# Routing tables of a mixture-of-experts kernel: the chain cut into pieces between steps, some operands in PSUM, and another order of the first loads

## The chip, the cores and the metric

The kernel runs on one core of a Trainium2 chip. The metric is device microseconds of one execution; the median of three timed runs of the kernel before is 277.56 us. Engines: PE multiplies matrices, DVE and ACT work elementwise out of SBUF and PSUM, POOL works on SBUF alone, SP issues transfers.

## The reference

The input x has 128 batch rows of 32 positions and 128 features. Two layers follow, each added to its input.

```python
# layer 0: the two best of eight experts for each batch row, and one shared expert
rw = softmax(cond_8);  w, sel = top_k(rw, 2);  w = w / w.sum(-1)
dense_w = zeros(B, E).at[row, sel].add(w)
for e in experts:
    out += dense_w[:, e] * (gelu(x @ gate_e) * (x @ up_e)) @ down_e
out += (gelu(x @ shared_gate) * (x @ shared_up)) @ shared_down
x = x + out
# layer 1: base product and low-rank parts, weighted by cond_8 for each row
x = x + x @ W_base.T + b_base + 2 * einsum(x @ As, Bs, cond_8)
```

Each of the eight experts has 512 inner features.

## The kernel before

Every matrix product is done as three products of float32 halves: high times high, high times low, low times high (helper product, lines 339 to 341). So each operand is split first: ACT copies the high part, DVE (or POOL) subtracts it and keeps the low part.

The work on PE is a row of 31 units. A unit takes one set of weights (gate, up, down; three chunks of 512 columns) through its inner features in steps. Step j makes the products G and U of the j-th 128 inner features; ACT takes gelu of G (line 555), DVE multiplies with U (line 804), ACT takes the high part (540) and DVE the low part (789), and two steps later PE makes the product D from them. Units 0 and 1 are the shared expert on the x tiles 0 and 1 (16 batch rows each, four steps). Units 2 to 24 are routed: seven "half" units of 8 rows with two steps, alternating with "mixed" ones of 16 rows at first, and full ones after them. Units 25 to 30 are the shared expert on the other six tiles, with layer 1 between their steps.

A routed unit takes the rows of one expert only. The routing chain finds them: a softmax and the two best of eight (DVE), two counting products on PE (433, 434), then on DVE (712 to 752) how many full and half units each expert gets, where they start and at which slot each row stands. Its end is slots_ready: at_slot and pos_rep, from which PE makes the table products (443 to 448) in three PSUM banks. ACT copies these to slot_i and pos_i (605, 606, tables_ready). POOL then gathers the rows of unit 2, of unit 3 and so on (979), one small copy for each row. The function experts (754) names the expert of each unit; SP loads that number and fetches its weights (304) into one of two buffers. A fetch waits until the low part of the weights that stood in the buffer is done: for unit 4 that is POOL's split_down of unit 2 (989), which stands behind the gathers of units 2 and 3.

The order on each engine is written out by hand. PE has the counting products, unit 0 with the table products after its second step, unit 1, unit 2. DVE has the whole chain ahead of unit 0's first multiplication. POOL splits two chunks of the shared weights (941), then the x tiles 1 to 6 (956), and waits for tables_ready and for the last x tile, which DVE splits (703), before the first gather. SP's queue starts with the conditions, the constants, and the shared weights and x in turn; then come the first expert fetches, the small loads of layer 1 (sixteen on line 318), and a loop of fetches.

## Time and profile before

| what | value |
|---|---|
| timed runs | 276.89, 277.56, 277.97 us |
| the profiled execution's span, first to last instruction | 276.2 us |
| PE busy | 256.0 us, 93% |
| DVE busy | 234.7 us, 85% |
| ACT busy | 183.2 us, 66% |
| POOL busy | 162.0 us, 59% |
| chain that ended last | PE 83%, DVE 6%, POOL 5% |

The span is shorter than the timed runs because these hold what lies ahead of the first and behind the last instruction. PE is the busiest engine and has most of the last chain, so the table says that PE bounds the run as a whole. It does not say where PE waits; the rows below do.

### The profile page before, as it was taken

How to read it: one execution, taken by the hardware profiler on the slowest of the kernel's cores; microseconds unless marked ns; L12 is line 12 of the kernel's file. 1: busy time of each engine (PE TensorE's matmuls, PEld its weight loads, DVE VectorE, ACT ScalarE, POOL GpSimd, SP SyncE). 2: the span in 40 equal slices, each digit the busy share in tenths (PEclk: the TensorE clock that was granted, in tenths of full speed). 3: DMA queues.
4: the chain of work that ended last, by engine and by line, in shares of the span. 5: the costliest groups of instructions: out<-in, count | busy, mean ns of one | idle time of the engine just before them, and what ended most of it. 6: DMA issues, size and time to landing. Idle time of an engine off the chain costs nothing.

```text
span 276.2 us, 5204 instructions
## 1 busy us (share of the span) xinstructions
PE 256.0 (93%) x1200; PEld 211.8 (77%) x1200; DVE 234.7 (85%) x386; ACT 183.2 (66%) x332; POOL 162.0 (59%) x472
## 2 busy tenths in 40 slices
PE   1729999999999999999999999999999999999955
PEld 1527788988888888888888888888887888888633
DVE  4997889999999989899999999998887787786861
ACT  6615778777777787787776778766555466556434
POOL 0853991949495857717654446660057777877720
PEclk9956999999999999999999999999999999999988
DMA  6804333333333334333333113300000010110104
GB/s 182 297 0 149 117 119 115 114 116 115 114 114 124 141 144 143 131 116 115 116 114 112 57 61 111 114 1 0 1 2 0 1 38 0 40 38 0 39 2 152
DMA packets 7041, 23.95 MB, mean 87 GB/s; under 512 B 1136, under 2 KB 1648, under 8 KB 7024
## 3 DMA queue, kind: packets, MB, share of 16 engines
q1 hardware_dynamic: 7024, 23.76, 25.1%
q8 instruction: 6, 0.10, 0.1%
q14 instruction: 11, 0.09, 0.1%
HBM read 21.66 MB, written 2.10 MB: 86 GB/s over the span
## 4 chain that ended last, share of the span: by engine, by line
PE 83%; DVE 6%; POOL 5%; POOLq 2%; issue 2%; DMA 1%; ACT 0%; SPq 0%; DVEq 0%
PE D L339 9%; PE D L340 9%; PE D L341 9%; PE G L339 9%; PE U L340 9%; PE G L340 9%; PE U L339 9%; PE G L341 9%; PE U L341 9%; POOL w_raw L1029 3%; POOL acc L1033 2%; POOLq L1020 1%; DMA acc<-xT 1%; PE OB L341 1%; PE OB L339 1%
## 5 line engine op out<-in xcount | busy, mean ns | idle before, releaser
L555 ACT ACTIVATE g<-G 128x512 f32<-128x512 f32 x110 | 65.9, 599 | 68.1 <-PE G L341 51.8
L804 DVE TENSOR_TENSOR g<-g,U 128x512 f32<-128x512 f32 x110 | 75.4, 686 | 27.4 <-PE U L341 22.8
L979 POOL CAST xg<-x_hl 128x64 fp32r x256 | 73.7, 340 | 32.7 <-issue 32.7
L789 DVE TENSOR_TENSOR a_lo<-g,a_hi 128x512 fp32r<-128x512 f32 x110 | 79.3, 721 | 0.2
L540 ACT ACTIVATE a_hi<-g 128x512 fp32r<-128x512 f32 x110 | 68.7, 624 | 10.2 <-DVE g L804 10.2
L1029 POOL TENSOR_TENSOR w_raw<-y 128x32 f32 x128 | 36.8, 325 | 28.6 <-DVE y L818 17.2
L784 DVE TENSOR_TENSOR w_lo<-w_raw,w_hi 128x512 fp32r<-128x512 f32 x62 | 44.0, 709 | 0.0
L535 ACT ACTIVATE w_hi<-w_raw 128x512 fp32r<-128x512 f32 x69 | 43.0, 623 | 0.0
L339 PE MATMUL D<-a_hi,w_hi 128*128 128x512 f32 (+1 forms) x92 | 33.4, 364 | 0.0
L340 PE MATMUL D<-a_lo,w_hi 128*128 128x512 f32 (+1 forms) x92 | 32.9, 358 | 0.0
L341 PE MATMUL D<-a_hi,w_lo 128*128 128x512 f32 (+1 forms) x92 | 32.8, 357 | 0.0
L340 PE MATMUL G<-xg,w_hi 128*128 128x512 f32 x64 | 25.0, 391 | 0.0
L339 PE MATMUL G<-xg,w_hi 128*128 128x512 f32 x64 | 25.0, 391 | 0.0
L339 PE MATMUL U<-xg,w_hi 128*128 128x512 f32 x64 | 25.0, 390 | 0.0
L340 PE MATMUL U<-xg,w_hi 128*128 128x512 f32 x64 | 25.0, 390 | 0.0
L341 PE MATMUL G<-xg,w_lo 128*128 128x512 f32 x64 | 24.9, 389 | 0.0
L341 PE MATMUL U<-xg,w_lo 128*128 128x512 f32 x64 | 24.9, 389 | 0.0
L989 POOL TENSOR_TENSOR w_lo<-w_raw,w_hi 128x512 fp32r<-128x512 f32 x7 | 10.0, 1426 | 24.1 <-ACT w_hi L535 24.1
L979 POOL CAST xg_half<-x_hl 128x64 fp32r x56 | 19.4, 393 | 4.7 <-issue 4.7
L339 PEld LDWEIGHTS D<-a_hi,w_hi 128*128 128x128 f32 x92 | 17.3, 189 | 4.3 <-DVE a_lo L789 1.9
L341 PEld LDWEIGHTS D<-a_hi,w_lo 128*128 128x128 f32 x92 | 17.3, 188 | 2.5
L340 PEld LDWEIGHTS D<-a_lo,w_hi 128*128 128x128 f32 x92 | 17.4, 189 | 2.3
(191 smaller groups left out, 486.7 us busy)
## 6 DMA issues: line engine op xcount, KB each, us to landing
w_raw<-skill_w SPq DMA_DIRECT2D x23, 768.0 KB, 4.3
acc<-xT SPq DMA_DIRECT2D x8, 256.0 KB, 5.7
out_dram<-w_raw SPq DMA_DIRECT2D x8, 256.0 KB, 2.0
w_raw<-shared_w SPq DMA_DIRECT2D x3, 256.0 KB, 4.4
cond_er<-condT SPq DMA_DIRECT2D x16, 4.0 KB
const_sb<-const SPq DMA_DIRECT2D x1, 216.0 KB, 4.9
const_sb<-const SPq DMA_DIRECT2D x1, 195.5 KB, 2.5
lora_raw<-lora_w SPq DMA_DIRECT2D x1, 192.0 KB, 6.4
```

The source lines that it names most:

```text
L339: pe.matmul(out, lhs[0], rhs[0], start=start, stop=False)
L340: pe.matmul(out, lhs[0], rhs[1], start=False, stop=False)
L341: return pe.matmul(out, lhs[1], rhs[0], start=False, stop=stop)
L535: act.activation(w_hi[par][:, c], w_raw[par][:, c], ACT.Copy).then_inc(whi_done, 1)
L540: act.activation(a_hi[a][:], g[a][:], ACT.Copy).then_inc(ahi_done, 1)
L555: act.activation(g[(ring + j) % NB][:], G[j % 2][:], ACT.Gelu_apprx_tanh).then_inc(gelu_done, 1)
L784: dve.tensor_tensor(w_lo[par][:, c], w_raw[par][:, c], w_hi[par][:, c].bitcast(f32), ALU.subtract).then_inc(full_down_lo_done if k == 2 el ...
L789: dve.tensor_tensor(a_lo[a][:], g[a][:], a_hi[a][:].bitcast(f32), ALU.subtract).then_inc(alo_done, 1)
L804: dve.tensor_tensor(g[a][:], g[a][:], U[j % 2][:], ALU.mult).then_inc(mul_done, 1)
L979: last = pool.tensor_copy(x[:, :, i * S:(i + 1) * S], flat[:, ds(row[i], 2 * S)].rearrange("p (k s) -> p k s", s=S))
L989: pool.tensor_tensor(w_lo[0][:, c], w_raw[0][:, c], w_hi[0][:, c].bitcast(f32), ALU.subtract).then_inc(half_down_lo_done, 1)
L1029: last = pool.tensor_tensor(pair[:, c:c + S], y[:, ds(at[2 * i], S)], y[:, ds(at[2 * i + 1], S)], ALU.add)
```

## The change

Five things are moved or replaced.

1. First loads: x tile 0 stands ahead of the constants in SP's queue, and the first chunk of the shared weights is issued by ACT. ACT splits x tile 0 ahead of the shared weights, and x tiles 1 to 7 in the steps of unit 0 (X_EARLY is 1, not 4). Its first, unused gelu, which loads the table, comes after the first chunk.
2. The routing chain on DVE becomes functions. count_units stands ahead of unit 0; keep_halves follows step 0 of unit 0, number_fulls and compare_units step 1, name_experts step 2, place_rows and mark_slots step 3.
3. Nine small arrays and a copy of a constant triangle lie in free columns of PSUM bank D1, so that each elementwise operation on two arrays in the pieces has one of them in PSUM. Where an array is needed both ways it is computed twice (rest and past_rest, start and start_again).
4. PE makes the table products after the first step of unit 1, not after the second of unit 0. ACT's copies of the tables move to that step of unit 1, and DVE's split of the last x tile to the second step of unit 1.
5. The split of unit 2's weights on ACT and DVE moves from steps 0, 1 and 2 of unit 1 to steps 2, 3 and 3.

On PE the table products (OB, HB and D from at_slot and pos_rep) stood behind U of unit 0's second step:

```order
L339 MATMUL U<-x_hl,sh_hi 128x512
L340 MATMUL U<-x_hl,sh_hi 128x512
L341 MATMUL U<-x_hl,sh_lo 128x512
L443 MATMUL OB<-at_slot,w_rep 128x312 x4
L446 MATMUL HB<-at_slot,b_rep 128x312 x2
L448 MATMUL D<-ident,pos_rep 128x128 x2
L339 MATMUL G<-x_hl,sh_hi 128x512
L340 MATMUL G<-x_hl,sh_hi 128x512
L341 MATMUL G<-x_hl,sh_lo 128x512
```

Now the same rows stand behind D of the fifth step:

```order
L339 MATMUL D<-a_hi,sh_hi 128x512
L340 MATMUL D<-a_lo,sh_hi 128x512
L341 MATMUL D<-a_hi,sh_lo 128x512
L443 MATMUL OB<-at_slot,w_rep 128x312 x4
L446 MATMUL HB<-at_slot,b_rep 128x312 x2
L448 MATMUL D<-ident,pos_rep 128x128 x2
L339 MATMUL G<-x_hl,sh_hi 128x512
L340 MATMUL G<-x_hl,sh_hi 128x512
L341 MATMUL G<-x_hl,sh_lo 128x512
```

Three steps' products have moved ahead of them; the products themselves are the same.

On DVE the end of the chain (from pos, the slot of each row) stood ahead of the first multiplication g<-g,U, and the naming of the experts after it:

```order
L747 TENSOR_REDUCE pos<-place_k 128x2
L751 TENSOR_SCALAR at_slot<-const_sb,pos 128x312 x2
L752 CAST pos_rep<-pos 128x256
L804 TENSOR_TENSOR g<-g,U 128x512
L760 TENSOR_TENSOR own<-const_sb,odd_before 1x184
L763 SCALAR_TENSOR_TENSOR owner<-const_sb,halves 1x8
L765 TENSOR_TENSOR past<-const_sb,start 1x23x7
L789 TENSOR_TENSOR a_lo<-g,a_hi 128x512
L770 TENSOR_TENSOR past<-own,owner 1x23x8
L772 TENSOR_REDUCE expert_f<-past 1x23
L773 CAST expert_i<-expert_f 1x23
```

Now the end of the chain stands behind the fourth multiplication and the third low part (a_lo), with D for the arrays that lie in bank D1:

```order
L816 TENSOR_TENSOR g<-g,U 128x512
L801 TENSOR_TENSOR a_lo<-g,a_hi 128x512
L768 SCALAR_TENSOR_TENSOR D<-start,HB 128x8
L769 SCALAR_TENSOR_TENSOR D<-at_half,D 128x8
L771 TENSOR_TENSOR moved<-in_half,D 128x8
L772 TENSOR_TENSOR D<-D,moved 128x8
L773 TENSOR_TENSOR place_k<-hot,D 128x16
L775 TENSOR_REDUCE pos<-place_k 128x2
L782 TENSOR_SCALAR at_slot<-const_sb,pos 128x312 x2
L783 CAST pos_rep<-pos 128x256
L816 TENSOR_TENSOR g<-g,U 128x512
```

The naming of the experts has moved ahead of it, into the step before; a multiplication or low part of unit 0 stands between the pieces.

The diff; the removed lines of the routing chain are those that the kernel above shows from 709 to 773.

```diff
@@ -56,7 +56,7 @@
 LATE = FIRST + MIXED
 GU = 2 * I
 WC = GU + NB * H
-X_EARLY = 4
+X_EARLY = 1
 NC = 3
 CH = WC // NC
@@ -154,24 +154,19 @@
         pos_rep = sb("pos_rep", [P, K, P], f32r)
         ident = sb("ident", [P, P], f32r)
         more = sb("more", [P, E, B // (T // 2)])
...
@@ -184,6 +179,11 @@
         U = [bank("U0"), bank("U1")]
         D = [bank("D0"), bank("D1")]
         HB, OB = bank("HB"), bank("OB")
+        small = [D[1][:, K * B + k * E:K * B + (k + 1) * E] for k in range(12)]
+        ceil_count, odd_before, past_rest, start_again, at_full, apart, place, owner, numbers = small[:9]
+        tri = D[1][:, K * B + 12 * E:K * B + (12 + E) * E].rearrange("p (e f) -> p e f", f=E)
         cond_in, const_in, const_rest_in = sem("cond_in"), sem("const_in"), sem("const_rest_in")
@@ -254,9 +254,10 @@
                 return v - LATE + HALF + 1
             return half(v - FIRST) + 1
-        def splits(kind):
+        def splits(kind, v=None):
+            if kind == "s":
+                return [(2, 1, 0), (3, 1, 1), (3, 1, 2)]
             if kind == "h":
                 return [(0, 1, 0), (1, 1, 1)]
             if kind == "m":
@@ -283,12 +284,11 @@
                 c = slice(k * CH, (k + 1) * CH)
                 sp.dma_start(w_raw[1][:, c], shared_w[:, c]).then_inc(shared_in[k], 16)
+            sp.dma_start(acc[:, 0:N], xT[:, 0:N]).then_inc(x0_in, 16)
             sp.dma_start(const_sb[:, 0:C_EARLY], const[:, 0:C_EARLY]).then_inc(const_in, 16)
-            load_shared(0)
-            sp.dma_start(acc[:, 0:N], xT[:, 0:N]).then_inc(x0_in, 16)
             load_shared(1)
+            load_shared(2)
             sp.dma_start(const_sb[:, C_EARLY:], const[:, C_EARLY:]).then_inc(const_rest_in, 16)
-            load_shared(2)
             for t in range(1, TILES):
                 sp.dma_start(acc[:, t * N:(t + 1) * N], xT[:, t * N:(t + 1) * N]).then_inc(x_in[t - 1], 16)
@@ -451,10 +451,10 @@
             pe.wait_ge(x_hi_done, 1)
             pe.wait_ge(x0_lo_done, 1)
-            unit(0, 0, "s", None, 0, t=0, after_step=[(1, table_products, ())])
+            unit(0, 0, "s", None, 0, t=0)
             pe.wait_ge(x_hi_done, 2)
             pe.wait_ge(x_lo_done, 1)
-            unit(1, 1, "s", "s", 0, t=1)
+            unit(1, 1, "s", "s", 0, t=1, after_step=[(0, table_products, ())])
             unit(2, 0, "h", "s", 0)
             with pe.Fori(3, 12, 4) as v:
                 unit(v, 1, "m", "h", 2, buf=0)
@@ -501,12 +501,12 @@
         @block.scalar
         def _(act):
+            act.dma_start(w_raw[1][:, 0:CH], shared_w[:, 0:CH]).then_inc(shared_in[0], 16)
             act.wait_ge(negmax_ready, 1)
             act.activation(expd[:], logits[:], ACT.Exp, bias=negmax[:, 1:2], scale=1.0,
                            accum_out=expsum[:, 0:1]).then_inc(exp_done, 1)
-            act.activation(gelu_unused[:], negmax[:, 1:2], ACT.Gelu_apprx_tanh)
             def split_x(t):
@@ -516,14 +516,13 @@
                                ).then_inc(x_hi_done, 1)
+            split_x(0)
             for k in range(NC):
                 act.wait_ge(shared_in[k], 16)
                 c = slice(k * CH, (k + 1) * CH)
                 act.activation(sh_hi[:, c], w_raw[1][:, c], ACT.Copy).then_inc(sh_hi_done, 1)
                 if k == 0:
-                    split_x(0)
-            for t in range(1, X_EARLY):
-                split_x(t)
+                    act.activation(gelu_unused[:], negmax[:, 1:2], ACT.Gelu_apprx_tanh)
             def split_weights(v, par, k):
@@ -556,7 +555,7 @@
                                    ).then_inc(gelu_done, 1)
                     if not (isinstance(v, int) and q == 0 or j == caught_up):
                         high_part(q - 1, (ring + j - 1) % NB)
-                    for k, on, chunk in splits(this) if nxt else ():
+                    for k, on, chunk in splits(this, v) if nxt else ():
                         if k == j:
                             split_weights(v + on, (par + on) % 2, chunk)
                     for k, f, args in between:
@@ -607,9 +606,8 @@
                                D[1][0:1, 0:K * B].rearrange("p (k b) -> p k b", k=K), ACT.Copy,
                                scale=float(S)).then_inc(tables_ready, 1)
-            unit(0, 0, ring=0, between=[((t - X_EARLY) // 2, split_x, (t,)) for t in range(X_EARLY, TILES)] + [(0, high_part, (0, 0)), (2, tables, ())],
-                 caught_up=1)
-            unit(1, 1, ring=0, nxt=True)
+            unit(0, 0, ring=0, between=[((t - X_EARLY) // 2, split_x, (t,)) for t in range(X_EARLY, TILES)])
+            unit(1, 1, ring=0, nxt=True, between=[(0, tables, ())])
             unit(2, 0, "h", ring=0, nxt=True)
             with act.Fori(3, 12, 4) as v:
                 unit(v, 1, "m", ring=2, nxt=True)
@@ -695,8 +693,6 @@
                 dve.tensor_tensor(sh_lo[:, c], w_raw[1][:, c], sh_hi[:, c].bitcast(f32), ALU.subtract
                                   ).then_inc(sh_lo_done[k], 1)
-            split_shared(0)
             def split_x(t, done):
                 dve.wait_ge(x_hi_done, t + 1)
@@ -705,72 +701,88 @@
                                   x_hl[:, t * T:(t + 1) * T, 0, :].bitcast(f32), ALU.subtract).then_inc(done, 1)
             split_x(0, x0_lo_done)
...
+            split_shared(0)
             seen(partly)
             dve.scalar_tensor_tensor(wn[:, 2, :], wn[:, 0, :], scale, wn[:, 1, :], ALU.mult, ALU.add
                                      ).then_inc(weights_ready, 1)
...
+            rank, length = HB[:, 0:E], HB[:, E:2 * E]
+            tables = (1, UNITS, E)
+            def count_units():
+                step(dve.tensor_copy(tri, const_sb[:, C_TRI8:C_B].rearrange("p (e f) -> p e f", f=E)))
+                step(dve.tensor_copy(numbers, const_sb[:, C_IOTA:C_IOTA + E]))
+                dve.wait_ge(counts_done, 1)
+                seen(step(dve.tensor_tensor(
+                    more[:], length.unsqueeze(2).to_broadcast([P, E, B // (T // 2)]),
+                    const_sb[:, C_STEP:C_TRI8].unsqueeze(1).to_broadcast([P, E, B // (T // 2)]), ALU.is_gt)))
+                step(dve.reduce_sum(ceil_count, more[:, :, 0:E], AX.X))
+                seen(step(dve.reduce_sum(counts[:], more[:, :, E:2 * E], AX.X)))
+                left = step(dve.tensor_tensor(odd[:], ceil_count, counts[:], ALU.subtract))
+                step(dve.scalar_tensor_tensor(rest[:], counts[:], -float(T), rank, ALU.mult, ALU.add))
+                step(dve.scalar_tensor_tensor(past_rest, counts[:], -float(T), rank, ALU.mult, ALU.add))
+                seen(left)
+                seen(step(dve.tensor_tensor(before[:, 0], tri, odd[:].unsqueeze(1).to_broadcast([P, E, E]), ALU.mult)))
+                step(dve.reduce_sum(odd_before, before[:, 0], AX.X))
+            def keep_halves():
+                seen(count[0])
+                halved = step(dve.scalar_tensor_tensor(halves[:], odd_before, float(HALF), odd[:], ALU.is_lt, ALU.mult))
+                step(dve.scalar_tensor_tensor(at_half[:], odd_before, -float(T // 2), rest[:], ALU.mult, ALU.add))
+                seen(halved)
+                step(dve.tensor_tensor(fulls[:], ceil_count, halves[:], ALU.subtract))
+                step(dve.scalar_tensor_tensor(in_half[:], past_rest, 0.0, halves[:], ALU.is_ge, ALU.mult))
+            def number_fulls():
                 seen(count[0])
                 seen(step(dve.tensor_tensor(
...
+                    before[:, 1], tri, fulls[:].unsqueeze(1).to_broadcast([P, E, E]), ALU.mult)))
+                step(dve.reduce_sum(start[:], before[:, 1], AX.X))
+                step(dve.reduce_sum(start_again, before[:, 1], AX.X))
+            def compare_units():
+                seen(count[0])
+                step(dve.tensor_tensor(
+                    own[:], const_sb[0:1, C_OWN:C_IOTA].unsqueeze(2).to_broadcast(tables),
+                    odd_before[0:1, :].unsqueeze(1).to_broadcast(tables), ALU.is_equal))
+                step(dve.scalar_tensor_tensor(
+                    owner[0:1, :], numbers[0:1, :], float(1 - E), halves[0:1, :], ALU.add, ALU.mult))
+                step(dve.tensor_tensor(
+                    past[:, :, 0:E - 1], const_sb[0:1, C_TILE:C_OWN].unsqueeze(2).to_broadcast([1, UNITS, E - 1]),
+                    start_again[0:1, 1:E].unsqueeze(1).to_broadcast([1, UNITS, E - 1]), ALU.is_ge))
+            def name_experts():
+                seen(count[0])
+                seen(step(dve.tensor_tensor(
+                    past[:, :, E - 1:], own[:], owner[0:1, :].unsqueeze(1).to_broadcast(tables), ALU.mult)))
                 seen(step(dve.reduce_sum(expert_f[:], past[:], AX.X)))
                 dve.tensor_copy(expert_i[:, 0:UNITS], expert_f[:]).then_inc(expert_ready, 1)
+            def place_rows():
+                seen(step(dve.scalar_tensor_tensor(at_full, start[:], float(T), rank, ALU.mult, ALU.add)))
+                seen(step(dve.scalar_tensor_tensor(
+                    apart, at_half[:], float(SLOTS - T // 2), at_full, ALU.add, ALU.subtract)))
+                seen(step(dve.tensor_tensor(moved[:], in_half[:], apart, ALU.mult)))
+                seen(step(dve.tensor_tensor(place, at_full, moved[:], ALU.add)))
+                seen(step(dve.tensor_tensor(
+                    place_k[:], hot[:], place.unsqueeze(1).to_broadcast([P, K, E]), ALU.mult)))
+                step(dve.reduce_sum(pos[:], place_k[:], AX.X))
+            def mark_slots():
+                dve.wait_ge(const_rest_in, 16)
+                seen(count[0])
+                for k in range(K):
+                    dve.tensor_scalar(at_slot[:, k, :], const_sb[:, C_IOTA:C_ID], pos[:, k:k + 1], None, ALU.is_equal)
+                dve.tensor_copy(pos_rep[:], pos[:].unsqueeze(2).to_broadcast([P, K, P])).then_inc(slots_ready, 1)
+            count_units()
             def slot_weights():
                 dve.wait_ge(tables_done, 1)
@@ -859,11 +871,11 @@
             def full(v, par, before="f"):
                 unit(v, par, "f", 2, split_steps(v, par, "f", "f") + [(3, finish_routed, (v - 1, 1 - par, before))])
-            unit(0, 0, ring=0, between=[(0, experts, (0,)), (0, low_part, (0, 0)), (0, experts, (1,)),
-                                         (2, split_x, (TILES - 1, x_last_lo_done))],
-                 caught_up=1)
+            unit(0, 0, ring=0, between=[(0, keep_halves, ()), (1, number_fulls, ()), (1, compare_units, ()),
+                                         (2, name_experts, ()), (3, place_rows, ()), (3, mark_slots, ())])
+            unit(1, 1, ring=0, between=[(1, split_x, (TILES - 1, x_last_lo_done))] + split_steps(1, 1, "s", "h")
+                 + [(3, finish_shared, (0, 0, 0))])
             weighed = slot_weights()
-            unit(1, 1, ring=0, between=split_steps(1, 1, "s", "h") + [(3, finish_shared, (0, 0, 0))])
             unit(2, 0, "h", 0, split_steps(2, 0, "h", "m") + [(1, finish_shared, (1, 1, 1))])
             seen(weighed)
             with dve.Fori(3, 12, 4) as v:
```

## Rows read from the trace of the kernel before

**Rows 1.** The waits of PE: engine, line, released by: us in total, times, longest.

```profile
PE OB L443 <- DVE pos_rep L752: 6.4, 1, 6.4
```

**Rows 2.** The half microseconds: us, busy us (operations) of PE, weight load, DVE, ACT, POOL; clock, DMA, GB/s.

```profile
14.50:15.00 0.50, 0.00 (x0) 0.00 (x0) 0.50 (x1) 0.00 (x0) 0.50 (x1) 0.87 0.00 0
...
25.00:25.50 0.50, 0.50 (x3) 0.38 (x3) 0.50 (x2) 0.00 (x0) 0.00 (x0) 0.89 0.70 221
```

**Rows 3.** The timeline, first 11 us: start, us, engine, line, operation, [idle before, releaser].

```profile
3.75 0.29 POOL L935 CAST b_rep<-const_sb 128x128 fp32r<-128x128 f32 x1 [3.27 <-DMA const_sb<-const]
...
4.65 0.16 DVE L686 TENSOR_TENSOR chosen<-hot 128x8 f32<-128x8 f32 x1
...
6.04 0.63 ACT L514 ACTIVATE x_hl<-acc 128x512 fp32r<-128x512 f32 x1 [0.79 <-DMA acc<-xT]
...
7.49 0.77 PE L339 MATMUL G<-x_hl,sh_hi 128*128 128x512 f32 x1 [1.54 <-DVE x_hl L703]
...
10.19 0.63 PE L339 MATMUL G<-x_hl,sh_hi 128*128 128x512 f32 x1
```

**Rows 4.** The timeline, 11 to 21 us: the routing chain on DVE, POOL beside it, the table products.

```profile
11.39 6.17 POOL L956 TENSOR_TENSOR x_hl<-acc,x_hl 128x512 fp32r<-128x512 f32 x5
...
13.05 0.16 DVE L740 SCALAR_TENSOR_TENSOR at_full<-start,HB 128x8 f32<-128x8 f32 x1
...
13.96 1.18 DVE L743 TENSOR_TENSOR moved<-in_half,apart 128x8 f32<-128x8 f32 x1
...
18.42 0.28 DVE L752 CAST pos_rep<-pos 128x256 fp32r<-128x256 f32 x1
...
18.76 1.41 PE L443 MATMUL OB<-at_slot,w_rep 128*128 128x312 f32 x4 [6.42 <-DVE pos_rep L752]
...
20.00 0.69 DVE L789 TENSOR_TENSOR a_lo<-g,a_hi 128x512 fp32r<-128x512 f32 x1
...
20.81 0.73 PE L339 MATMUL G<-x_hl,sh_hi 128*128 128x512 f32 x1
...
20.98 0.50 DVE L772 TENSOR_REDUCE expert_f<-past 1x23 f32<-1x345 f32 x1
```

**Rows 5.** The timeline, 24 to 48 us: what hangs on the tables, up to unit 4.

```profile
24.99 0.69 DVE L703 TENSOR_TENSOR x_hl<-acc,x_hl 128x512 fp32r<-128x512 f32 x1
...
25.94 10.10 SPq L318 DMA_DIRECT2D cond_er<-condT  x16
...
26.75 1.97 POOL L979 CAST xg_half<-x_hl 128x64 fp32r x8 [4.43 <-issue]
...
27.04 0.40 PE L339 MATMUL G<-x_hl,sh_hi 128*128 128x512 f32 x1
...
28.74 4.79 POOL L979 CAST xg<-x_hl 128x64 fp32r x16
...
33.91 1.51 POOL L989 TENSOR_TENSOR w_lo<-w_raw,w_hi 128x512 fp32r<-128x512 f32 x1 [0.38 <-ACT w_hi L535]
...
35.52 0.28 PE L339 MATMUL G<-xg_half,w_hi 128*128 128x256 f32 x1
...
37.47 6.73 SPq L304 DMA_DIRECT2D w_raw<-skill_w  x2
...
39.79 0.40 PE L339 MATMUL G<-xg,w_hi 128*128 128x512 f32 x1
...
43.86 0.62 ACT L535 ACTIVATE w_hi<-w_raw 128x512 fp32r<-128x512 f32 x1
...
44.95 0.60 ACT L555 ACTIVATE g<-G 128x512 f32<-128x512 f32 x1 [0.47 <-DVE a_lo L789]
...
46.24 0.68 DVE L789 TENSOR_TENSOR a_lo<-g,a_hi 128x512 fp32r<-128x512 f32 x1
...
47.40 0.39 PE L339 MATMUL D<-a_hi,w_hi 128*128 128x512 f32 x1
```

**Rows 6.** The DMA issues on the page: name, queue, count, KB each, median us to landing.

```profile
w_raw<-skill_w SPq DMA_DIRECT2D x23, 768.0 KB, 4.3
```

More of the change, by code:

```diff
@@ L726, in _ @@
-            seen(masked)
-            ordered = step(dve.reduce_sum(odd_before[:], before[:, 0], AX.X))
-            seen(ordered)
-            halved = step(dve.scalar_tensor_tensor(halves[:], odd_before[:], float(HALF), odd[:], ALU.is_lt, ALU.mult))
-            far = step(dve.scalar_tensor_tensor(at_half[:], odd_before[:], -float(T // 2), rest[:], ALU.mult, ALU.add))
-            seen(halved)
-            filled = step(dve.tensor_tensor(fulls[:], counts[:, :, 0], halves[:], ALU.subtract))
-            inside = step(dve.scalar_tensor_tensor(in_half[:], rest[:], 0.0, halves[:], ALU.is_ge, ALU.mult))
```

49 lines of the change are left out of this document (1 added, 48 removed).

## The prediction

> **What bounds the kernel now.** I read the page's table of busy times first, then PE's waits, the granted clock in half microseconds, the timelines of the first 48 us, and last the DMA issues. PE stands at 93% of the span, and one wait of PE stands far above the others of the run: 6.4 us before the table products on line 443, released by the last piece of the routing chain on DVE (line 752) [rows 1]. That wait lies inside unit 0, after its second step, because the products stand there in PE's order. It costs twice: the clock falls at about 14.9, while PE stands still (since 18.76 - 6.42 = 12.34 [rows 4]), and is back only at about 25.1 [rows 2]. From 18.76 to 25.1 PE therefore works at the 1.2 GHz level: a step of six 512-column products takes 2.70 us (7.49 to 10.19, also at that level) [rows 3], against 2.12 for a step of nine at 2.4 GHz (27.04 to 35.52 is four of them) [rows 5]. After 25 PE runs without a gap until the tail, so what is won ahead of 35 us is won in the end, provided nothing later holds PE up.
>
> Why the chain is long is in [rows 4]: POOL splits x in five operations of 1.23 us from 11.39 on. Inside that stretch a DVE operation of eight elements with both inputs in SBUF (moved, line 743) takes 1.18, one with an input in PSUM (at_full, line 740) takes 0.16. The first kind ends where a POOL operation ends; the second does not wait.
>
> **The change, part by part.**
>
> *The start.* The constants now come behind x, and the first third of the shared weights on ACT's queue. Before, the constants landed first (POOL, which waits for them, starts at 3.75), and x as third large transfer at 6.04 [rows 3]. Now the constants are the third. Bounds for their landing are thus 3.75 and 6.04; I take 5.4, near the later end, since they are smaller than x and one issue stands less ahead of them. From there: choosing the experts 0.4 (three operations like line 686's 0.16), and beside the counting products DVE does one small operation and the splits of x and of the first third, 2 x 0.69 [rows 3, 4]. PE starts unit 0 at 5.4 + 0.4 + 0.2 + 1.4 = 7.4, against 7.49. So the new order of the queue is worth 0.1, between +0.6 and -1.7. ACT's own DMA issue delays its exponent by some 0.6 (sixteen issues in 10.10 on SP [rows 5]); the chain behind it waits for the constants anyway. The gelu table load moves behind the first shared split; it is covered while PE works at the first G.
>
> The Trainium skill (DMA: Bandwidth & Descriptors, Issuing engines are not separate DMA queues) says that transfers issued from several engines interleave on the same 16 DMA engines. By that the constants share with all that was issued before them and would land towards 6.0, with PE's start at 8.0.
>
> *The chain on DVE.* Counting up to odd_before, eleven small operations, ends at about 9.5, ahead of the first product in U (7.4 + 2.70 = 10.1), so it costs PE nothing. The rest stands between steps 0 to 3. The second multiplication can start when the second step's U is there, at about 12.4 (twice 2.6 at half clock, the clock rising on the way as it did before). From there to slots_ready DVE has three multiplications and three low parts of 0.69 each (4.1) [rows 4], fifteen small operations at about 0.25 (0.16 for line 740, 0.50 for line 772 [rows 4]; 3.8), and the three slot operations with line 752 as last, 0.95 (0.67 and 0.28): 8.9 us. Added are waits for POOL. The new operands in PSUM free the small operations, as line 740 shows, but the low parts keep two SBUF inputs, and POOL's splits of x now fall beside them. Bounds: nothing, and five whole splits of 1.23, 6.2. I take half a split for each low part and a little for the cast of the expert numbers, 2.1. So slots_ready comes at 12.4 + 8.9 + 2.1 = 23.4, between 21.3 and 27.5; before it was 18.7 [rows 4]. The chain ends 4.7 us later than before, but PE has by then done five steps instead of two.
>
> The Trainium skill (VectorE: DVE Perf Modes, Mode 2x_2P) says that a one-tensor fp32 operation from SBUF takes both read ports, which (SBUF — State Buffer, two separate sides) POOL's operations shut out. By that the slot marks wait too where the last split still runs, up to 1.23 more, and slots_ready is 24.6; no row here shows a slot mark beside POOL.
>
> *PE to the start of unit 2.* The table products took 2.05 (18.76 to 20.81) at half clock [rows 4], so about 1.05 at full: done at 24.5. Three steps at 2.12 follow, and unit 2 could start at 30.9, against 35.52 [rows 5]. The 6.4 us wait turns into several short ones: at D of steps 2, 3 and 4, where the low part is late, and before the tables.
>
> *What hangs on the tables.* POOL's gathers wait for the tables and for DVE's split of the last x tile, which now stands behind the sixth step's multiplication and low part: 24.5 + 1.42 (G and U) + 3 x 0.69 = 28.0. Before, that split ended at 24.99 + 0.69 = 25.68. So POOL's chain starts 2.3 us later. What follows is read off [rows 5]: 1.07 until the first gather, 1.97 for it, the second from 28.74 to 33.53, the low part of unit 2's down weights until 35.42, of which 0.38 waited for ACT and now doesn't. That is 9.36 from the split's end. So the first gather is ready at 31.05 (unit 2 starts 4.45 earlier than before), the second at 35.9 (unit 3 starts 3.9 earlier than its 39.79), and the fetch of the weights of unit 4 is free to go at 37.4. Before it went at 37.47, because SP was issuing the sixteen small DMAs until 36.04 and then loaded the expert's number; now SP is there first and waits. The weights land 4.3 later [rows 6], at 41.7. ACT splits them at 43.86, after a landing at 41.8: 2.1 in hand. Behind that ACT waits 0.47 before the next gelu, and the low part that hangs on it ends at 46.92, 0.48 ahead of the D product at 47.40 [rows 5]: 1.0 more. So PE may run 3.1 earlier than before at this point and no more, plus the 0.07 of the fetch.
>
> **The sum.** The smallest of 4.45, 3.9 and 3.2 carries to the end: 3.2 us. The profiled execution's span is 276.2, the median of the timed runs 277.56; the difference of 1.4 lies around the span and stays. 277.56 - 3.2 = 274.4.
>
> **The rivals.**
> 1. *The clock falls again.* PE now pauses in pieces, some 4 us in all between 14 and 23, and the rows show a fall after a pause of about 2.5 us (12.34 to 14.9 [rows 2, 4]); no pause here is that long alone, but they come close together. With the tables and the sixth step at half clock, 1.0 and 1.2 are lost, the last split ends at 30.2, and 1.0 is left of the 3.2: 276.5; with half of it lost 275.5. The Trainium skill (TensorE: Matmul & The Clock Gate, Part 1) says that the gate looks at activity in steps that do not start with the kernel, so the same pauses may trip it in one run and not in another. By that this case's times would scatter.
> 2. *The weights of unit 4 do not bind,* since the landing or DVE is quicker than I have it. Then the gathers decide: 3.9 to 4.5, 273.1 to 273.7, and with no waits for POOL 272.3.
> 3. *Slower: operands in PSUM do not free the small operations.* Place: DVE between 8 and 24. Each would wait for one POOL operation as line 743 does (1.18), until POOL's work there, about 11 us, is done; slots_ready moves to as much as 30, the last split to 34.6, and the time to 277.56 + 3.4 = 281. It decides from slots_ready at 26.6 on (no gain) and 28.0 (slower by 0.5%). Against it stands line 740 at 0.16 in mid-split; for it, that this is one row.
> 4. *No change:* the low parts wait nearly a whole split each and slots_ready is at 25.5 to 27.5, which leaves 1.1 to -0.9: 276.5 to 278.5.
>
> **How the numbers follow.** Forecast (2.4 to 4 us won) 0.55, rival 1 0.2, rival 2 0.08, rival 4 0.1, rival 3 0.07. The forecast's own range is 273.5 to 275.2. The range for 8 in 10 leaves out rival 3, the late half of rival 4 and the early end of rival 2: 272.9 to 276.9. Half a percent, 1.4 us, is what a measurement can tell: faster than 276.17 are the forecast, rival 2 and most of rival 1, 0.78; within it the rest of rival 1 and most of rival 4, 0.15; slower 0.07.
>
> **What would show it.** Right: PE's wait at the table products under 2 us; low parts in the first 20 us longer than 0.69; small DVE operations near 0.16 beside POOL; slots marked at 23 to 24; unit 2 starting near 31; a wait of PE or ACT at the weights of unit 4 near 42. Wrong: small operations of 1.2 beside POOL (rival 3), a clock of 0.5 between 20 and 27 (rival 1), unit 3 to 4 without any wait (rival 2), or PE's start after 8.

## The result and the profile after

The changed kernel takes 275.85 us (median of 7 runs, 274.98 to 277.88) against 277.3 of the kernel before (7 runs, 276.7 to 277.97): ratio 0.9951, 95% interval 0.993 to 0.9973. That is 1.45 us won, where 3.2 were forecast; 275.85 lies inside the range. A second measurement gives 0.9935 (0.9913 to 0.9958), 1.72 us. One run of all that follow, the 278.6 of the kernel with the old loads, lies over 1.5% above the fastest of its kernel, and its ratio leaves it out.

The two profiles show another number. The span fell from 276.2 to 273.2, by 3.0, and through the whole middle of the run, from 50 to 252 us, PE stands 3.25 ahead of where it stood. So the traces show the forecast's 3.2 and the timed medians half of it. Why these differ is what the experiments are about; first the new profile.

PE's waits after the change (engine, line, released by: us in total, times, longest):

```profile
PE D L339 <- DVE z_lo L844: 3.5, 1, 3.5
PE D L339 <- DVE a_lo L801: 2.4, 4, 0.8
PE OB L443 <- DVE pos_rep L783: 1.1, 1, 1.1
PE G L339 <- POOL xg_half L991: 0.9, 1, 0.9
```

The 6.4 at the table products [rows 1] has become 1.1. In its place stand four short waits of D for a low part, 2.4 in all, and 0.9 for the first gather. The wait for z_lo is in the tail.

The timeline of the first 8 us of the changed kernel (start, us, engine, line, operation, [idle before, releaser]):

```profile
3.37 0.16 DVE L662 TENSOR_REDUCE negmax<-logits 128x1 f32<-128x8 f32 x1 [3.37 <-DMA logits<-cond]
...
5.94 0.17 DVE L678 TENSOR_TENSOR hot<-const_sb,top_f 128x16 f32<-128x16 f32 x1 [0.58 <-DMA const_sb<-const]
5.97 0.30 POOL L947 CAST b_rep<-const_sb 128x128 fp32r<-128x128 f32 x1 [5.50 <-DMA const_sb<-const]
...
7.84 0.76 PE L339 MATMUL G<-x_hl,sh_hi 128*128 128x512 f32 x1 [0.34 <-DVE sh_lo L693]
```

Choosing the experts now waits for the constants, 0.58, and PE starts unit 0 at 7.84, where before it was 7.49 [rows 3].

The same timeline from 11 to 24 us, the pieces of the chain beside POOL's splits of x:

```profile
11.25 8.42 POOL L968 TENSOR_TENSOR x_hl<-acc,x_hl 128x512 fp32r<-128x512 f32 x6
...
11.64 0.17 DVE L735 TENSOR_TENSOR fulls<-D,halves 128x8 f32<-128x8 f32 x1
...
11.71 0.40 PE L339 MATMUL U<-x_hl,sh_hi 128*128 128x512 f32 x1
...
12.69 0.69 DVE L816 TENSOR_TENSOR g<-g,U 128x512 f32<-128x512 f32 x1 [0.81 <-PE U L341]
13.30 1.04 DVE L801 TENSOR_TENSOR a_lo<-g,a_hi 128x512 fp32r<-128x512 f32 x1
...
14.48 0.47 PE L339 MATMUL D<-a_hi,sh_hi 128*128 128x512 f32 x1 [0.48 <-DVE a_lo L801]
...
18.98 1.24 DVE L801 TENSOR_TENSOR a_lo<-g,a_hi 128x512 fp32r<-128x512 f32 x1
...
21.43 0.67 DVE L782 TENSOR_SCALAR at_slot<-const_sb,pos 128x312 fp32r<-128x312 f32 x2
22.02 0.28 DVE L783 CAST pos_rep<-pos 128x256 fp32r<-128x256 f32 x1
22.36 0.84 PE L443 MATMUL OB<-at_slot,w_rep 128*128 128x312 f32 x4 [1.12 <-DVE pos_rep L783]
```

The low parts, which read two arrays in SBUF, take 1.04 to 1.24 beside POOL, not 0.69. The subtraction "fulls", with one operand in bank D1, takes 0.17 in the middle of a split. (The product "moved", 1.18 before [rows 4], takes 0.16 now, but it starts at 20.55, after the last split has ended at 19.7, and so tells nothing about POOL.) PE reaches the table products after five steps and waits 1.12.

The same timeline up to the weights of unit 4:

```profile
26.45 0.69 DVE L699 TENSOR_TENSOR x_hl<-acc,x_hl 128x512 fp32r<-128x512 f32 x1
...
28.21 2.72 POOL L991 CAST xg_half<-x_hl 128x64 fp32r x8 [8.54 <-issue]
...
30.99 0.39 PE L339 MATMUL G<-xg_half,w_hi 128*128 128x256 f32 x1 [0.92 <-POOL xg_half L991]
...
35.44 0.49 PE L339 MATMUL G<-xg,w_hi 128*128 128x512 f32 x1
...
36.61 10.45 SPq L304 DMA_DIRECT2D w_raw<-skill_w  x3
...
40.87 0.63 ACT L534 ACTIVATE w_hi<-w_raw 128x512 fp32r<-128x512 f32 x1 [0.86 <-DMA w_raw<-skill_w]
```

Against [rows 5], unit 2 starts 4.53 earlier (35.52 to 30.99) and unit 3 4.35 (39.79 to 35.44). From there to unit 4 the lead shrinks to 3.2, and ACT waits 0.86 for unit 4's weights. This is the chain that the forecast drew.

### The profile page after: what moved, and what is told of

It is laid out like the page before. It is cut to its first block, busy times and chain, and to the rows that moved or that the text cites. A ratio compares the mean times of both kernels' runs of the same rounds, so it can differ in the third digit from the quotient of the medians.

```text
span 273.2 us, 5209 instructions
## 1 busy us (share of the span) xinstructions
PE 254.9 (93%) x1200; PEld 208.9 (76%) x1200; DVE 229.5 (84%) x391; ACT 182.6 (67%) x332; POOL 163.8 (60%) x472
## 4 chain that ended last, share of the span: by engine, by line
PE 64%; POOL 13%; POOLq 7%; DVE 7%; issue 6%; DMA 2%; SPq 0%; ACT 0%; DVEq 0%
POOL w_raw L1041 8%; PE G L339 7%; PE D L339 7%; PE G L340 7%; PE U L339 7%; PE U L341 7%; PE G L341 7%; PE U L340 7%; PE D L340 7%; PE D L341 7%; POOLq L1032 5%; POOL acc L1045 4%; DVE a_lo L801 2%; DMA const_sb<-const 2%; DVE g L816 2%
## 5 line engine op out<-in xcount | busy, mean ns | idle before, releaser
L801 DVE TENSOR_TENSOR a_lo<-g,a_hi 128x512 fp32r<-128x512 f32 x110 | 81.6, 741 | 0.1
L1041 POOL TENSOR_TENSOR w_raw<-y 128x32 f32 x128 | 37.4, 328 | 28.6 <-DVE y L830 17.2
L991 POOL CAST xg_half<-x_hl 128x64 fp32r x56 | 20.1, 404 | 8.5 <-issue 8.5
L339 PE MATMUL G<-xg,w_hi 128*128 128x512 f32 x64 | 25.1, 393 | 0.0
```

Source lines behind the costliest of these rows:

```text
L339: pe.matmul(out, lhs[0], rhs[0], start=start, stop=False)
L801: dve.tensor_tensor(a_lo[a][:], g[a][:], a_hi[a][:].bitcast(f32), ALU.subtract).then_inc(alo_done, 1)
L991: last = pool.tensor_copy(x[:, :, i * S:(i + 1) * S], flat[:, ds(row[i], 2 * S)].rearrange("p (k s) -> p k s", s=S))
L1041: last = pool.tensor_tensor(pair[:, c:c + S], y[:, ds(at[2 * i], S)], y[:, ds(at[2 * i + 1], S)], ALU.add)
```

## The experiments

The theory, after the result: the clock's half-speed stretches fall at different places in different executions, and one profile of before is one draw of them. The rival: the clock plays no part, and the missing gain is a wait that the profiles don't show.

**Both kernels again, unchanged.**

> The kernel before once more, for the spread of its runs. Theory (clock): the profiled run of before had its clock back only at 25.1 us, and with 276.2 us of span it stands at the slow end of its runs. Then the spans of these runs lie between 274.9 and 276.2, the shorter ones with a higher mean clock (0.975 to 0.985), and a profile of a shorter run has the clock back before 25.1, about 0.45 us of span for each us. Rival (transfers): the spans spread as much at one and the same mean clock and time of return, and it is a landing of a transfer or a DVE wait that moves.

> The changed kernel once more, for the spread of its runs. Theory (clock): its profiled run, 273.2 us of span, is at the fast end, with the first rise of the clock at 11.5 us; other runs rise later, up to 14.9, and have spans up to 274.6 at the same mean clock, and some fall again between 15 and 24 (mean clock 0.98, span 276). A profile of a run of 274 or more shows the 512-column products of unit 0 at the 0.43 us spacing beyond 11.5. Rival (transfers): the rise stands at 11.5 as before, and the constants land later than 5.9 or the weights of unit 4 later than 40.9.

Before again: 276.96 against 276.97 of its own 30 comparison runs, ratio 0.9993 (0.9977 to 1.0009). The changed kernel again: 275.25, ratio 0.9935. In every one of these executions the timed number is 1.72 to 1.94 above its span; in the very first profile of before (276.2) that gives about 278.0. If the profile is of one of the timed runs, it is thus of the 277.97 run, the slowest of the three shown, and not of the median. Two profiles of one kernel now stand beside each other. The half microseconds of before, second profile (columns as in [rows 2]):

```profile
15.00:15.50 0.50, 0.00 (x0) 0.00 (x0) 0.50 (x1) 0.00 (x0) 0.50 (x1) 0.62 0.00 0
...
21.50:22.00 0.50, 0.50 (x3) 0.40 (x2) 0.50 (x1) 0.00 (x0) 0.50 (x1) 0.55 0.00 0
22.00:22.50 0.50, 0.50 (x4) 0.40 (x3) 0.50 (x2) 0.36 (x1) 0.06 (x1) 1.00 0.00 0
```

The clock falls at about 15.1 as in the first profile, but is back at 21.9 and not at 25.1 [rows 2]. PE is then 1.5 us ahead of the first profile from 30 us to 230, with the same instructions. Of this the tail takes back 0.8: PE works at half speed there from 264.3 to 271.1, in the first profile only from 267.5 to 270.9. So this run took 277.38, more than the median. A product of that stretch (timeline; it takes 0.39 to 0.40 at full speed):

```profile
265.60 0.63 PE L340 MATMUL D<-z_lo,lora_hi 128*128 128x512 f32 x1
```

The mean granted clock of the single runs says how usual that is. Of the 30 comparison runs on this chip 22 have 0.981, with a mean of 276.8 us; the other eight have 0.973 to 0.975, as both profiled executions do, and a mean of 277.6. So most runs lose less to the clock than the profiled ones. But at 0.981 alone the runs reach from 275.67 to 277.96: the expectation that the shorter runs are those with the higher clock came true on the average only, and the spans went below its 274.9, to 274.3.

The changed kernel, second profile, PE in unit 0 (timeline):

```profile
12.73 0.63 PE L341 MATMUL U<-x_hl,sh_lo 128*128 128x512 f32 x1
13.15 0.63 PE L339 MATMUL G<-x_hl,sh_hi 128*128 128x512 f32 x1
13.58 0.56 PE L340 MATMUL G<-x_hl,sh_hi 128*128 128x512 f32 x1
13.98 0.40 PE L341 MATMUL G<-x_hl,sh_lo 128*128 128x512 f32 x1
14.22 0.40 PE L339 MATMUL U<-x_hl,sh_hi 128*128 128x512 f32 x1
```

Products follow one another every 0.43 until about 14.0 and every 0.24 from then; in the first profile the change stands at about 11.5 (the 0.40 at 11.71 above). This costs 0.97 through the middle of the run. In before the 6.4 us wait would have hidden the same delay. In the changed kernel's tail it is the other way round. First profile, then second:

```profile
263.92 0.63 PE L339 MATMUL D<-z_hi,lora_hi 128*128 128x512 f32 x1 [3.54 <-DVE z_lo L844]
...
269.96 0.69 ACT L589 ACTIVATE w_raw<-D,bias_sb 128x512 f32<-128x512 f32 x1
```

```profile
264.88 0.50 PE L339 MATMUL D<-z_hi,lora_hi 128*128 128x512 f32 x1 [3.54 <-DVE z_lo L844]
...
269.36 0.69 ACT L589 ACTIVATE w_raw<-D,bias_sb 128x512 f32<-128x512 f32 x1
```

Behind the same wait of 3.54 the first runs at half clock (0.63) to 267.5 and needs 6.04 to its last ACT operation, the second 4.48: 1.56 us. So the lead of the changed kernel at 100 us, by which pair of profiles one takes:

| lead, us | clock up at 11.5 (changed) | clock up at 14.0 (changed) |
|---|---|---|
| clock back at 25.1 (before) | 3.25 | 2.3 |
| clock back at 21.9 (before) | 1.8 | 0.8 |

The forecast rests on the first row, and its assumption for unit 0 on the first column. At the end of the span the four pairs lie 3.0, 2.3 (first column), 3.6 and 2.9 (second column) apart, as the tails differ too. None of them is as low as the medians' 1.45 and 1.72: both profiled runs of before are at the slow end of theirs (278.0 and 277.38), those of the changed kernel are each the fastest of its seven. No run near a median was profiled, so the table shows how far the clock alone moves the lead, not how the medians come about.

**The first loads in the old order.**

```diff
+            sp.dma_start(const_sb[:, 0:C_EARLY], const[:, 0:C_EARLY])
+            load_shared(0)
             sp.dma_start(acc[:, 0:N], xT[:, 0:N])
...
-            act.dma_start(w_raw[1][:, 0:CH], shared_w[:, 0:CH])
```

> The changed kernel with the first loads, and the first splits on ACT and DVE, in the order of the kernel before (constants first, then the shared weights and x in turn, all on SP). Theory: the new order of the loads is worth nothing or costs a little: the constants land near 3.7 instead of 5.9 and unit 0 starts at 7.5 as in the kernel before instead of 7.84, so the time is 0 to 0.5 us below that of the changed kernel. Rival: x first is what lets the chain and unit 0 run side by side, and without it the time is 0.5 to 1.5 us above it.

275.62 (10 runs, 273.92 to 278.6), ratio 0.9941 (0.9915 to 0.9967): the same as the changed kernel. The start itself did move (timeline):

```profile
2.40 0.16 DVE L662 TENSOR_REDUCE negmax<-logits 128x1 f32<-128x8 f32 x1 [2.40 <-DMA logits<-cond]
...
4.35 0.29 POOL L947 CAST b_rep<-const_sb 128x128 fp32r<-128x128 f32 x1 [3.87 <-DMA const_sb<-const]
...
7.17 0.77 PE L340 MATMUL G<-x_hl,sh_hi 128*128 128x512 f32 x1 [1.15 <-DVE x_hl L699]
```

With the old order PE starts 0.67 earlier, but from 15 us on it is no longer ahead, and neither order can be told from the other in the time.

**The small arrays in SBUF.**

```diff
-        small = [D[1][:, K * B + k * E:K * B + (k + 1) * E] for k in range(12)]
+        small_sb = sb("small_sb", [P, 12 * E])
+        small = [small_sb[:, k * E:(k + 1) * E] for k in range(12)]
```

and the triangle in the same way.

> The changed kernel with the nine small arrays and the triangle in SBUF instead of PSUM bank D1; order and everything else as changed. Theory (PSUM frees them): each small DVE operation with two SBUF inputs beside POOL's splits then takes up to 1.2 us, slots_ready moves from 22.3 to 25 to 29, and the time is 3 to 6 us above that of the changed kernel, above the kernel before. Rival: only the placing between the steps counts, and the time stays within 0.5 us of the changed kernel.

278.6 (10 runs, 277.82 to 279.31), ratio 1.0059 (1.0038 to 1.0079). Timeline of DVE, and PE's wait behind it:

```profile
12.66 1.23 DVE L737 TENSOR_TENSOR fulls<-small_sb,halves 128x8 f32<-128x8 f32 x1
...
18.19 1.22 DVE L754 SCALAR_TENSOR_TENSOR small_sb<-small_sb,halves 1x8 f32<-1x8 f32 x1
...
20.90 0.50 PE L341 MATMUL D<-a_hi,sh_hi 128*128 128x512 f32 x1 [2.74 <-DVE a_lo L803]
```

Eight elements take 1.22 and 1.23 beside POOL, where the changed kernel needed 0.17 for the same subtraction, the D products wait up to 2.74, and the clock is down from 21.6 to 25.0: PE is 2.9 behind the changed kernel from unit 2 on. Cutting the chain without the PSUM operands is slower than not cutting it. This is rival 3's mechanism, and its price is 3.35.

**The clock held up in both kernels.** Products of no use, 512 columns in bf16, stand in PE's waits: in before 14 around the counting products, 36 ahead of the table products, 14 in the tail; in the changed kernel 12 ahead of the counting products and 14 in the tail.

```diff
+            for _ in range(14):
+                pe.matmul(D[1][:], warm[:, 0:P], warm[:], start=True, stop=True)
             lora_in_products(7, *TAIL[7][0:2])
```

> The kernel before, with matrix products of no use (bf16, 512 columns, into a bank that is overwritten later) in PE's idle time: 8 and 6 around the counting products, 36 ahead of the table products in the 6.4 us wait, 14 in the tail's wait for z_lo. Theory 'the phase of the clock': the spread of the runs of either kernel, and the part of the forecast that did not come, is time at half clock, of which before loses some 3 us from 18.8 on (its chain of routing still ends at 18.7, so the first steps at full speed win nothing) and some 1.5 in the tail. With the clock held up, 276.97 becomes 274.0 (273.2 to 274.8), with the runs within 0.6 us of one another. Rival 'idle time': the changed kernel wins by filling PE's idle wait with real work and the clock has no part; then nothing moves here, 277.0, or it is slower by what the useless products push back.

> The changed kernel with 12 useless products ahead of the counting products and 14 in the tail's wait for z_lo. Theory 'the phase of the clock': the tail's slow stretch (3.4 us at half clock in most runs) goes, 1.5 us; unit 0's first steps run at full clock, so the second multiplication and all behind it come 1.0 to 1.8 earlier: 272.5 (271.8 to 273.7), runs within 0.6 us. Against the kernel before with its clock held up this leaves 1.5 us for the change itself. Rival 'idle time': 275.3, as without.

Before becomes 274.22 (273.93 to 274.5; ratio 0.991, 0.9892 to 0.9929), the changed kernel 272.52 (272.17 to 273.72; ratio 0.9862, 0.9837 to 0.9888), against 276.9 of before on the same chip (275.91 to 278.17). Work that computes nothing wins 2.7 us, and the spread of before falls from 2.3 (13 runs) to 0.6 (5 runs). The spread of the changed kernel did not fall to the expected 0.6: two of its five runs, at a clock of 0.993 and 0.994, are 0.8 and 1.2 above the median. The rival in which the clock plays no part is excluded. Both kernels win about the same. What is left between the kernels is 1.7. Of that some is the filling's own (before, timeline):

```profile
11.94 7.94 PE L447 MATMUL OB<-warm 128*128 128x512 bf16 x36
...
18.11 0.28 DVE L764 CAST pos_rep<-pos 128x256 fp32r<-128x256 f32 x1
...
19.53 0.93 PE L452 MATMUL OB<-at_slot,w_rep 128*128 128x312 f32 x4
```

The slots are ready at 18.4 and the tables begin at 19.5, 1.1 later than without filling (PE started 0.34 behind the start of pos_rep [rows 4]). How much of that reaches the end was not tried, so by this estimate the change is worth between 0.6 and 1.7 us at a steady clock.

**The same in one place each.** Before with 20 of these products in the 6.4 us wait alone, and the changed kernel with 14 in the tail alone:

```diff
             def table_products():
+                for _ in range(20):
+                    pe.matmul(OB[:], warm[:, 0:P], warm[:], start=True, stop=True)
                 pe.wait_ge(slots_ready, 1)
```

> The kernel before with 20 useless products in the 6.4 us wait ahead of the table products, and nowhere else. Theory 'the phase of the clock': the fall in the wait (at 14.9 and 15.1 in the two profiles of before) doesn't come, so the steps from 18.76 on run at full clock. Against a run whose clock is back at 21.9 that is some 1.4 us, against one at 25.1 some 2.9: 275.4 (274.9 to 275.9), with a smaller spread than before; the tail's loss stays. Rival 'idle time': the wait is as long as it was, so 277.0.

> The changed kernel with 14 useless products in the tail's wait for z_lo, and nowhere else. Theory 'the phase of the clock': the slow stretch that most runs show there (264.1 to 267.5 in the profile) goes, which the two profiles of the changed kernel put at 1.6 us: 273.8 (273.3 to 274.4). Rival 'the tail is bound by DVE and ACT, not by the clock': 275.3.

Before with its wait filled: 276.24 (10 runs, 274.19 to 277.8) against 277.86 on that chip, ratio 0.9936 (0.9906 to 0.9965). The changed kernel with its tail filled: 273.51 (273.4 to 274.42), ratio 0.9854 (0.9831 to 0.9876), inside the range expected; the rival, a tail bound by DVE and ACT, had 275.3. The tail alone thus gives 1.7 of the 2.7, measured against 275.25. Timeline of before with the filled wait:

```profile
12.66 4.54 PE L443 MATMUL OB<-warm 128*128 128x512 bf16 x20
...
18.72 0.83 PE L448 MATMUL OB<-at_slot,w_rep 128*128 128x312 f32 x4 [1.51 <-DVE pos_rep L757]
...
19.84 0.45 PE L341 MATMUL G<-x_hl,sh_hi 128*128 128x512 f32 x1
```

The table products start at 18.72, as before (18.76), take 1.12 and not 2.05, and the clock stays. The chain is not a microsecond shorter, and still the ratio is that of the whole change, 0.9936 beside 0.9951 and 0.9935. The absolute 276.24 missed the expected 275.4, as before itself ran 0.9 slower on that chip: 14 of its 15 single runs there had a clock of 0.973 to 0.975, against 8 of 30 on the chip of the second measurement. On the other chip the same filling may thus win less; it was not run there. The spread did not shrink as expected either (274.2 to 277.8), and the clock sorts it: two runs at 1.0 take 274.2 and 274.5, six at 0.992 to 0.994 take 275.7 to 276.7, two at 0.979 and 0.986 take 277.8 and 277.4. The profiled run, one of the six, lost its clock in the tail (265.4 to 268.8).

The profiles of these two runs show what the clock was worth in the forecast's 3.2. In both the clock is up from about 13 us to the tail. From 50 us on PE stands 1.8 to 1.85 ahead of the first profile of before in the one, 3.2 to 3.3 in the other. So, by one profile of each, 1.85 of the 3.25 between the first two profiles comes back with the clock alone, and 1.4 is what the change of the chain is worth.

**Unit 2's down weights on DVE.** POOL no longer makes that low part behind the gathers of unit 3, so the fetch of unit 4's weights needn't wait for them.

```diff
-            split_down(2)
...
+            unit(2, 0, "h", 0, [(0, first_down, ())] + split_steps(2, 0, "h", "m") + [(1, finish_shared, (1, 1, 1))])
```

> The changed kernel, with the low part of unit 2's down weights made by DVE in unit 2's first step instead of by POOL behind the gathers of unit 3. So the fetch of unit 4's weights can go 1.3 us or more earlier. Theory (the prediction's term 'fetch(4)'): PE's lead over before falls from 3.56 in unit 3 to 3.2 at unit 4 because of that fetch; without it 3.6 to 4.0 are left: 0.4 to 0.8 faster than the changed kernel, 274.6, and ACT's wait for the weights of unit 4 (0.86) is gone. Rival: the lead is lost to the gather of unit 3 and to DVE, not to the fetch; then 275.3, or slower by DVE's extra 0.7.

> Both of the last two together: useless products ahead of the counting products and in the tail, and unit 2's down weights on DVE. If the two gains add: 272.5 - 0.5 = 272.0 (271.3 to 272.8). If the clock has no part, as unit 2's down weights on DVE alone, 274.6.

Alone: 274.79 (8 runs, 274.18 to 276.37), ratio 0.9936 (0.9914 to 0.9959); the time can't be told from the changed kernel's. The trace can (timeline):

```profile
33.52 0.72 DVE L882 TENSOR_TENSOR w_lo<-w_raw,w_hi 128x512 fp32r<-128x512 f32 x1
...
34.41 5.38 SPq L304 DMA_DIRECT2D w_raw<-skill_w  x2
35.41 0.49 PE L339 MATMUL G<-xg,w_hi 128*128 128x512 f32 x1 [0.41 <-POOL xg L997]
```

The fetch goes at 34.41 instead of 36.61. PE is 0.5 ahead of the changed kernel's first profile at unit 2 (its unit 0 started 0.31 earlier), level with it at unit 3 (35.41 and 35.44), where it waits 0.41 for the gather, and 1.0 ahead at unit 4, where ACT no longer waits for the weights. So the fetch did hold it, by 1.0. Near 126 us 0.3 of this is lost again; why was not looked into. Together with the filling it was 273.73 (273.38 to 273.76), ratio 0.9893 (0.9875 to 0.9911): 1.2 slower than the filling alone, a miss of my expectation. Timeline of that kernel:

```profile
13.25 7.15 POOL L984 TENSOR_TENSOR x_hl<-acc,x_hl 128x512 fp32r<-128x512 f32 x5
...
19.24 1.63 DVE L790 TENSOR_SCALAR at_slot<-const_sb,pos 128x312 fp32r<-128x312 f32 x2
...
21.13 0.84 PE L448 MATMUL OB<-at_slot,w_rep 128*128 128x312 f32 x4 [2.07 <-DVE pos_rep L791]
```

and its half microsecond behind:

```profile
22.00:22.50 0.50, 0.50 (x5) 0.50 (x3) 0.27 (x1) 0.00 (x0) 0.00 (x0) 0.53 0.80 332
```

PE came to the tables sooner. The slot marks fell beside POOL's last splits (to 20.40) and took 1.63 for 0.67. PE stood still for 2.07, and the clock was down from 22.0 to 25.4: rival 1, in a kernel one step away from the changed one. The moved down weights act only behind 33 us, so no way is seen in which they cause this. The profile shows PE's unit 0 starting 0.55 earlier than with the filling alone; why all five runs have the lower clock (0.993 and 0.994) is open.

**That wait filled too.** Eight useless products ahead of the table products, without and with unit 2's down weights on DVE.

```diff
             def table_products():
+                for _ in range(8):
+                    pe.matmul(OB[:], warm[:, 0:P], warm[:], start=True, stop=True)
                 pe.wait_ge(slots_ready, 1)
```

> The changed kernel with useless products ahead of the counting products (12), ahead of the table products (8) and in the tail (14). Theory: two of the five runs of the kernel with the first and the last of these were 1.0 to 1.5 slower, at a mean clock of 0.993, because the wait of 1.1 us before the table products, behind shorter pauses, let the clock fall there. With that wait filled: 272.2 (271.7 to 272.6), all runs within 0.6 us of one another. Rival: the fall has another place (D products, unit 2); then two of five are slow again.

> The same with unit 2's down weights on DVE in unit 2's first step. Without the 8 products ahead of the table products this kernel lost the clock from 22.0 to 25.3 in its profile, after PE had stood still for 2.07 us. Theory: with them the clock stays, PE reaches the second step of unit 1 some 0.3 earlier than in the kernel without the move of the down weights, and 0.3 to 0.5 more is won at the fetch of unit 4's weights: 271.5 (271.0 to 272.1). Rival: the clock falls all the same, or the useless products push the tables back: 273.4.

Without: 272.65 (272.57 to 274.24), ratio 0.9823 (0.9797 to 0.9849). Five of six runs lie within 0.1; one is 1.6 slower at a clock of 0.994, and where it lost it is open, since no profile was taken of it. One slow run in six after two in five is too few to say that the filled wait is what held the clock. With: 272.34 (5 runs, 272.22 to 272.53), ratio 0.9802 (0.978 to 0.9824), the fastest version and 0.8 above what was expected, outside the range given. Its timeline:

```profile
20.06 1.67 PE L445 MATMUL OB<-warm 128*128 128x512 bf16 x7
20.18 0.68 DVE L792 TENSOR_SCALAR at_slot<-const_sb,pos 128x312 fp32r<-128x312 f32 x2
...
21.38 0.92 PE L450 MATMUL OB<-at_slot,w_rep 128*128 128x312 f32 x4
```

The tables follow the filling (seven of the eight products are in the records) at once, the clock stays, and at unit 4 PE is 0.5 ahead of the kernel with the first filling alone, having been 0.5 behind at unit 3: the fetch is worth 1.0 here too, and 0.2 of it is lost again near 125 us. It beats the changed kernel's 275.25 and 275.85 by about 3 us, and by ratio before by 2%, on the chip on which before ran 0.9 slower.

## Why the prediction was right and wrong, point by point

**What failed: the sum's last line.** It took the profile's 3.2 off the median, with "the difference of 1.4 lies around the span and stays". What lies around the span is 1.7 to 1.9 in every run. So the profiled execution of before was a run of about 278.0 us, and 278.0 - 3.2 = 274.8, against 274.98 of the changed kernel's profiled run. From the 3.0 between these two spans to the medians' 1.45 there are two steps: before's profiled run lies 0.7 above its median of 277.3, and the changed kernel's lies 0.87 below its median of 275.85. The term mis-sized is thus the half-speed stretch from 18.76 to 25.1, read as a property of the kernel. With its end at 21.9 it is 1.5 us smaller, most runs of before have a higher mean clock than the profiled one, and with before's wait filled 1.4 is left of the lead of 3.25. What lifts the changed kernel's median above its profile no profile shows; the late rise below, 0.97, would do it, and the other runs' mean clock is the same 0.994 but for one. The timed runs' spread of 1.08 us stood in the table ahead, and the prediction did not ask which of them had been profiled. That 275.85 lies in the range all the same is luck: the range reaches that far for rival 1, a fall of the clock between 14 and 23, and no profile of the changed kernel shows one there.

**What failed beside it: the clock at the start.** "The clock rising on the way as it did before" put the second multiplication at 12.4; 12.69 in the first profile, 13.46 in the second, where PE sped up at 14.0. Before, that could cost nothing; now the chain follows PE, and it costs 0.97.

**Rival 1** saw the scatter but put it in the pauses between 14 and 23 of the changed kernel alone. Its time, 275.5 to 276.5, holds the first median, but the place is another: between 14 and 23 the clock stayed up in both profiles of the changed kernel. It fell there in variants with longer waits. One of its seven runs, in each of the two measurements, has a lower mean clock (0.980, 0.985); where they lost it no profile says. What the profiles show of the scatter sits at the start, in the tail, and in before's own fall. On this the Trainium skill (TensorE: Matmul & The Clock Gate, Part 1) says that the gate works in steps not tied to the kernel's start; the trace agrees, 21.9 and 25.1 for the same instructions.

**What held, in the profile.** Constants: 5.94, inside the bounds, later than the 5.4 chosen, and PE's start 7.84 for 7.4. By what the Trainium skill (DMA: Bandwidth & Descriptors, Issuing engines are not separate DMA queues) says, that transfers from several engines interleave, the prediction had 6.0 and 8.0, which is nearer. Small operations with an operand in PSUM, beside POOL: 0.15 to 0.22 for most, up to 0.33 for the comparisons over 184 elements. Low parts: 1.04, 1.23 and 1.24, waits of 1.4 in all where half a split each made 1.8. Slots at 22.3, within its bounds and 1.1 earlier than the 23.4 taken; tables done 23.5 for 24.5; last split of x 27.14 for 28.0. The gather then took 2.72, not 1.97, so that two misses cancelled at unit 2 (30.99 for 31.05). Unit 3: 35.44 for 35.9. Fetch 36.61 for 37.4, landing 40.87 for 41.7, 4.3 later as before. The lead at unit 4: 3.2 for 3.2. That the fetch binds there is shown by the run that took it away: it costs 1.0 between units 3 and 4, where the prediction had 0.7 (3.9 to 3.2).

**The slot marks** did not wait in the changed kernel (0.67), as POOL's splits were over at 19.7. In the variant where they fell beside them they took 1.63. The Trainium skill (VectorE: DVE Perf Modes, Mode 2x_2P) says that such a one-tensor operation takes both read ports; the trace agrees there, and in the changed kernel the case did not arise.

**Rivals 2 to 4.** Rival 2 would have given 0.7 to 1.3 more than the forecast; the fetch taken away gave 1.0 at unit 4, 0.7 at the end of the profile, and nothing that the medians can tell. Rival 3 (1.2 for each small operation) is what the kernel with SBUF arrays does, at 278.6 and not 281. Rival 4, low parts waiting a whole split, did not come (waits of 0.35 to 0.55).

## What to carry to other kernels

A profile is one execution: before its span is set against a median, find out which of the timed runs it was (its span plus the constant around it), and whether a half-speed stretch in it would end at the same place in another. A long wait of PE has two prices, the idle time and the clock behind it, and the second can be had back alone: 20 products without use in the wait won 1.6 us, by ratio as much as rewriting the chain, though on a chip where before loses more to the clock. After the chain is cut, fill what waits are left in the same way, and measure with the clock held up on both sides when half a percent matters.

## What was not expected of the hardware

- Useless bf16 products in PE's waits win 2.7 us of 277 (1.0%) in either kernel, and bring the spread of the runs of before from 2.3 to 0.6 us.
- One kernel loses different amounts to the clock in different sessions: on three chips 22 of 30, 5 of 13 and 1 of 15 runs of before had a mean clock of 0.981; the others, at 0.973 to 0.975, are 0.8 to 0.9 us longer on the average.
- The granted clock reads 1.00 while products of 512 columns start every 0.43 us at the start of the run (7.84 to 11.5), the spacing of the 1.2 GHz level; there the spacing shows the clock, the column doesn't.
- With a large load issued by ACT at the same time and x tile 0 behind it on SP, the first small load landed at 3.37 instead of 2.40, and the order of the first loads was worth nothing in the end.
